# Second projection: who turns the first round's residues, and when the last mix's first chunk is loaded

## The edit

In round 0 the residue copies (`yl` to `ytl`) of even pieces are done by ScalarE and those of odd pieces by VectorE; GpSimd keeps the copies of the high halves, and from round 1 on does both as before. Whoever waited for GpSimd's count also waits for the two new ones. The buffers of the last mix's first chunk (`pa0`, `pb0`) are allocated ahead of the projection, and its `yh`, `yth1` and `ytl1` lie in them. In the last round, after the first store, SyncE waits until these are free and the earlier stores have landed, and loads all of chunk 0 but the blocks of `b_parts` still to be stored; these follow behind the last store. The last mix no longer loads chunk 0.

```diff
@@ mix
+        early = residual is not None
+        pa = [p.pa0 if early and k == 0 else sb(f"pa{k}", [128, KT, N, 2, CH], F16) for k in range(2)]
+        pb = [p.pb0 if early and k == 0 else sb(f"pb{k}", [128, KT, NB, 2, CH, IB], F16) for k in range(2)]
...
-                for piece in range(8):
-                    load(0, 0, piece)
+                if not early:
+                    for piece in range(8):
+                        load(0, 0, piece)
@@ project1
-        yh = [sb(f"yh{k}", [C, UR, 128], F16) for k in range(YR)]
+        HALF = 128 * 128
+        left_over = lambda at, n: p.parts0[:, at:at + n].rearrange("p (r j) -> p r j", j=128)
+        yh = [left_over(2 * HALF + k * UR * 128, UR * 128) for k in range(YR)]
         yl = [sb(f"yl{k}", [C, UR, 128], F16) for k in range(YR)]
-        yth = [sb(f"yth{k}", [C, 128, 128], F16) for k in range(2)]
-        ytl = [sb(f"ytl{k}", [C, 128, 128], F16) for k in range(2)]
+        yth = [sb("yth0", [C, 128, 128], F16), left_over(0, HALF)]
+        ytl = [sb("ytl0", [C, 128, 128], F16), left_over(HALF, HALF)]
...
+        def low_by(v):
+            if v < U:
+                return "act" if v % 2 == 0 else "dve"
+            return "pool"
+        def wait_turned(engine, v):
+            engine.wait_ge(turned, v)
+            for sem, who in ((low_by_act, "act"), (low_by_dve, "dve")):
+                done = sum(low_by(w) == who for w in range(v))
+                if done:
+                    engine.wait_ge(sem, done)
+        def turn_low(engine, copy, sem, v):
+            u = v % U
+            engine.wait_ge(x_lo, v + 1)
+            copy(ytl[(v // U) % 2][:, :, u * UR:(u + 1) * UR],
+                 yl[u % YR][:, :, :].rearrange("p r j -> p j r")).then_inc(sem, 1)
...
+                def load_next_stage(rest):
+                    last = 2 * G
+                    b_of = lambda kt, at: (p.pb0[:, kt, at, :, :, :].rearrange("p b q c i -> p (b q c i)"),
+                                           p.b_parts[0, kt, :, at, :].rearrange("p b n -> p (b n)"))
+                    if rest:
+                        jobs = [b_of(KT - 1, slice(last, p.NB))]
+                    else:
+                        jobs = [b_of(kt, slice(0, p.NB)) for kt in range(KT - 1)] + [b_of(KT - 1, slice(0, last))]
+                        for z in range(4):
+                            at = slice(z * (p.NB // 4), (z + 1) * (p.NB // 4))
+                            jobs.append((p.pa0[:, :, at.start * IB:at.stop * IB, :, :].rearrange("p t i q c -> p t (i q c)"),
+                                         p.a_parts[0, :, :, at, :].rearrange("t p b n -> p t (b n)")))
+                    for dst, src in jobs:
+                        sp.dma_start(dst, src).then_inc(p.mix1_loaded[0], 16)
...
+                        if q == SQUARES and s == 1:
+                            sp.wait_ge(projected, first_batch(q))
+                            wait_turned(sp, SQUARES * U)
+                            for pair in range(first_batch(q) // (2 * B) - SR, first_batch(q) // (2 * B)):
+                                sp.wait_ge(stored[pair % SR], 16 * (pair // SR + 1))
+                            load_next_stage(False)
                 for k in range(SR):
                     sp.wait_ge(stored[k], 16 * (SQUARES * G // SR))
+                load_next_stage(True)
... ScalarE, behind the eviction of each batch
+                            if not right and m == 0:
+                                turn_low(act, lambda to, of: act.activation(to, of, ACT.Copy), low_by_act, 2 * s)
... VectorE, behind the subtraction of each batch
+                            if not right and m == 2:
+                                turn_low(dve, dve.tensor_copy, low_by_dve, 2 * s + 1)
```

More of the change, by code:

```diff
@@ L715, in mix @@
         sb = lambda n, s, d: ctx.enter_context(nc.sbuf_tensor(name + n, s, d))
-        pa = [sb(f"pa{k}", [128, KT, N, 2, CH], F16) for k in range(2)]
-        pb = [sb(f"pb{k}", [128, KT, NB, 2, CH, IB], F16) for k in range(2)]
+        early = residual is not None
+        pa = [p.pa0 if early and k == 0 else sb(f"pa{k}", [128, KT, N, 2, CH], F16) for k in range(2)]
+        pb = [p.pb0 if early and k == 0 else sb(f"pb{k}", [128, KT, NB, 2, CH, IB], F16) for k in range(2)]
         OR = 4
@@ L723, in mix @@
                 for k in range(2)]
-        loaded = [p.sem(f"{name}_parts_loaded{k}") for k in range(2)]
+        loaded = p.mix1_loaded if early else [p.sem(f"{name}_parts_loaded{k}") for k in range(2)]
         mixed = p.sem(f"{name}_mixed")
@@ L1251, in project1 @@
         turned = p.sem("sq_turned")
+        low_by_act = p.sem("sq_low_turned_by_act")
+        low_by_dve = p.sem("sq_low_turned_by_dve")
         projected = p.sem("sq_projected")
@@ L1336, in body @@
                         if r and g == 0:
-                            pe.wait_ge(turned, q * U)
+                            wait_turned(pe, q * U)
                         for m in range(B):
@@ L1363, in turn @@
                     at = slice(u * UR, (u + 1) * UR)
+                    alone = low_by(q * U + u) != "pool"
                     pool.wait_ge(x_hi, q * U + (u + 1))
                     pool.sem_inc(turning, 1)
[L1366 to L1369, removed]
+                    copy = pool.tensor_copy(yth[k][:, :, at], yh[u % YR][:, :, :].rearrange("p r j -> p j r"))
+                    if not alone:
+                        pool.wait_ge(x_lo, q * U + (u + 1))
+                        pool.sem_inc(turning, 1)
+                        copy = pool.tensor_copy(ytl[k][:, :, at], yl[u % YR][:, :, :].rearrange("p r j -> p j r"))
+                    copy.then_inc(turned, 1)
                 def body(q, k, left, right):
@@ L1384, in split @@
                     if v >= YR:
-                        act.wait_ge(turned, q * U + u - (YR - 1))
+                        wait_turned(act, v - (YR - 1))
                     act.activation(yh[u % YR][:, :, :], x[v % XR][:, :, :], ACT.Copy, scale=p.st1[:, 0:1]).then_inc(x_hi, 1)
@@ L1508, in build @@
             join0(nc, p, io)
+        p.parts0 = sb("parts0", [128, 2 * KT * N * 2 * CH], F16)
+        half = KT * N * 2 * CH
+        p.pa0 = p.parts0[:, 0:half].rearrange("p (t i q c) -> p t i q c", t=KT, i=N, q=2)
+        p.pb0 = p.parts0[:, half:2 * half].rearrange("p (t b q c i) -> p t b q c i", t=KT, b=p.NB, q=2, c=CH)
+        p.mix1_loaded = [p.sem(f"mix1_parts_loaded{k}") for k in range(2)]
         project1(nc, p)
```

## The program it belongs to

```
pair  = groupnorm(x1)                                     # x1: result of the first layer
left  = einsum('bikd,ed->bike', pair, Wa) + ba
right = einsum('bkjd,ed->bkje', pair, Wb) + bb
out   = x1 + pair + einsum('bikd,bkjd->bijd', left, right)   # one 384x384 product per channel d
```

## The kernel as it stood

| what | value |
|---|---|
| median of the timed runs | 4302.11 us |
| the profiled execution's own time | 4307.13 us |
| its span | 4305.4 us |
| granted TensorE clock, mean | 0.952 |
| TensorE busy | 3601.4 us (84%) |
| VectorE busy | 2875.2 us (67%) |
| ScalarE busy | 2474.9 us (57%) |
| GpSimd busy | 2395.8 us (56%) |
| DMA share, tenths, last eight of 40 slices | 8 9 9 9 9 9 9 8 |
| moved in the last eight slices | 296, 402, 406, 406, 407, 405, 404, 333 GB/s |
| TensorE idle before L814 (both mixes), ended by the DMA of the parts | 236.3 us |
| chunk pieces `mix_pb`, `mix_pa` | 1152 KB each, 10.3 and 12.9 us to landing |

### One profiled run, no edit

How to read it: one execution, slowest core, us unless ns; L and a number is a source line. 1 busy time by engine, 2 the same in 40 slices (tenths; PEclk the granted TensorE clock), 3 DMA queues, 4 the chain that set the end, 5 groups by cost and what they waited for, 6 DMA issues and landing times. The chain is left out here.

```text
span 4305.4 us, 83894 instructions
## 1 busy us (share of the span) xinstructions
PE 3601.4 (84%) x29669; PEld 2922.1 (68%) x29669; DVE 2875.2 (67%) x5124; ACT 2474.9 (57%) x3849; POOL 2395.8 (56%) x1223
## 2 busy tenths in 40 slices
PE   6995999999998799997688888767777767887887
PEld 3554888888887688886344444457777765676666
DVE  7985777777776466667788888768888862222222
ACT  5874777777776455554566666546666642222222
POOL 1114666666665455554688888799999940000000
PEclk9997999999999899998899999989999988998899
DMA  7774898989887999995888888579999989999998
GB/s 245 266 256 161 289 315 285 317 292 309 299 290 218 365 373 384 382 380 216 312 324 323 324 324 321 220 224 328 325 329 327 327 296 402 406 406 407 405 404 333
DMA packets 959421, 1367.90 MB, mean 318 GB/s; under 512 B 25082, under 2 KB 817076, under 8 KB 953140
## 3 DMA queue, kind: packets, MB, share of 16 engines
q1 hardware_dynamic: 959284, 1366.01, 89.9%
HBM read 834.48 MB, written 531.44 MB: 317 GB/s over the span
## 5 line engine op out<-in xcount | busy, mean ns | idle before, releaser
L814 PE MATMUL mix_bank<-mix_pb,mix_pa 128*128 128x384 f16 x2304 | 771.0, 335 | 236.3 <-DMA mix_pa<-a_parts 236.3
L815 PE MATMUL mix_bank<-mix_pb,mix_pa 128*128 128x384 f16 x2304 | 769.0, 334 | 0.0
L816 PE MATMUL mix_bank<-mix_pb,mix_pa 128*128 128x384 f16 x2304 | 768.7, 334 | 0.0
L643 PE MATMUL zset<-const_rows,pj_rt 128*128 128x256 f16 x2304 | 628.7, 273 | 45.1 <-DMA pj_rt<-norm_rows 45.1
L1352 PE MATMUL sqbank<-kap,half_ones 128*128 128x128 f16 x2304 | 512.7, 223 | 180.1 <-DVE sq_stage L1419 137.7
L645 PE MATMUL zset<-wh,pj_yh 128*128 128x256 f16 x2304 | 628.8, 273 | 0.0
L646 PE MATMUL zset<-wl,pj_yh 128*128 128x256 f16 x2304 | 628.7, 273 | 0.0
L647 PE MATMUL zset<-wh,pj_yl 128*128 128x256 f16 x2304 | 628.6, 273 | 0.0
L910 DVE SCALAR_TENSOR_TENSOR mix_o<-mix_bank,mix_res 128x384 f32<-128x384 f32 x384 | 206.5, 555 | 565.1 <-PE mix_bank L816 401.3
L697 DVE SCALAR_TENSOR_TENSOR zset<-zset,pj_sig 128x512 f32<-128x512 f32 x576 | 401.9, 699 | 267.6 <-ACT pj_sig L669 267.6
L814 PEld LDWEIGHTS mix_bank<-mix_pb,mix_pa 128*128 128x128 f16 x2304 | 332.5, 144 | 300.9 <-issue 241.8
(11 more groups left out here) (228 smaller groups left out, 10071.9 us busy)
## 6 DMA issues: line engine op xcount, KB each, us to landing
mix_pb<-b_parts SPq DMA_DIRECT2D x128, 1152.0 KB, 10.3
mix_pa<-a_parts SPq DMA_DIRECT2D x128, 1152.0 KB, 12.9
x_rows<-in_x SPq DMA_DIRECT2D x24, 3072.0 KB, 14.9
r_rows<-r_full SPq DMA_DIRECT2D x24, 3072.0 KB, 18.8
a_parts<-pj_stage_a SPq DMA_DIRECT2D x72, 1024.0 KB, 5.2
b_parts<-pj_stage_b SPq DMA_DIRECT2D x72, 1024.0 KB, 9.0
ab_sum<-mix_o SPq DMA_DIRECT2D x128, 576.0 KB, 7.8
join_x<-in_x SPq DMA_DIRECT2D x96, 768.0 KB
```

Of the source, the lines that this page charges most:

```text
L643: pe.matmul(dst, lhsT=rt[k][:, t0 // QT, kt * 128:(kt + 1) * 128], rhs=p.const_rows[:, u, w], start=True, stop=False)
L814: pe.matmul(dst, lhsT=a_hi, rhs=b_hi, start=(kt == 0), stop=False)
L815: pe.matmul(dst, lhsT=a_hi, rhs=b_lo, start=False, stop=False)
L816: last = pe.matmul(dst, lhsT=a_lo, rhs=b_hi, start=False, stop=(kt == KT - 1))
```

## Forecast, written ahead of the run

The prediction took GpSimd's copies to bound the projection's first round, then ScalarE and VectorE, and DMA the last mix. 4302 - 14 (first round) - 9 (handover) = 4279 us, 8 times in 10 between 4264 and 4292.

## Timing with the edit

Run time stayed within half a per cent, down by 0.19%.

The changed kernel takes 4292.83 us (median of 20 runs, 4283.06 to 4300.37) against 4301.43 us for the kernel before (20 runs, 4293.65 to 4307.46): ratio 0.9981, 95% interval 0.9974 to 0.9987, that is 8.6 us less. The forecast was 4279 us with a range of 4264 to 4292; the way was right, the size less than half of it.

What follows compares the result with a forecast made beforehand.

Steps and rivals of the forecast that it cites:

- 14 us for the first round: Second projection's first round: eight two-piece steps take some 68 us in place of 77, with shorter splits and lead; 14 us gained.
- 9 us for the handover: Projection's last round into last mix: early load fills some 8 us of idle DMA time, mix starts with chunk nearly complete; 9 us.
- the price of the moved copies: First round: a residue copy on ScalarE or VectorE was assumed to cost about a ScalarE split, 1.15 us; no row had one.
- GpSimd in the first round: Projection's first round before the change: GpSimd sets the pace with two turning copies a piece, pieces 4.84 us apart.
- a loop of about 8.5 us: First round: a two-piece step through ScalarE and VectorE, with two handovers, takes about 8.5 us against 9.68.
- eight shorter steps: First round: eight two-piece steps of about 8.5 us take some 68 us in place of 77.
- shorter splits: First round: VectorE's splits, 1.84 us in the loop, should be shorter beside an idler GpSimd; no separate size given.
- a head start of GpSimd: First round: a lead of four pieces helps towards the 14 us; no separate size given.
- Later rounds keep their GpSimd pace and only start earlier: Projection's rounds after the first: GpSimd still sets their pace, so they only begin earlier; no further gain counted.
- the 24 us of the whole load: Handover: the whole load's time for 9.4 MB moved ahead, refused as the gain because only filled idle DMA time pays.
- The strongest way to the slower side: First round: copies take ScalarE and VectorE 2.97 us, loop over 12 us, some 20 us lost; kernel about 4313 us.

## Review

### Why the prediction was right about the way and wrong about the size

**What happened.** The kernel became 8.6 us faster (4301.43 to 4292.83 us), where 23 us were forecast: 14 us for the first round, whose residue copies went from GpSimd to ScalarE and VectorE, and 9 us for the handover to the mix, whose first chunk is loaded early. The step that failed first is the price of the moved copies, and it is the main cause of the missing part. ScalarE needs 1.96 us and VectorE 2.21 us for a residue copy, both were put at 1.15 us. VectorE's own work is 1.05 us, close to what was put for it; what was put at nothing is its wait for the copy that GpSimd still runs, as the two engines exclude each other there. ScalarE's 1.96 us are its own time: it took as long when GpSimd's copies were short. A step of the first round, two pieces, takes 9.18 us against 9.57 before. With GpSimd's own copies of that round cut to 4 of 128 columns, VectorE's copy fell to 1.05 us, the step to 8.01 us, and the whole projection ended 8.4 us earlier. Part of that, 3.8 us, comes before the first store, where VectorE's splits no longer wait for GpSimd's copies either. The traced stages give 7.5 us for the projection and 4.2 us for the handover, 3 us more together than the timed runs; that remainder is not explained.

**The limit before: GpSimd in the first round.** The forecast held GpSimd's two copies a piece for the limit, and said that without the residue copies a step would close a loop of about 8.5 us. Right for the first round. The loop through ScalarE and VectorE (two splits, two evictions and a copy there; a split, a subtraction and a copy here) is the one the trace shows, with ScalarE's splits waiting 28.1 us for VectorE's copy. The step that failed is its size: with 1.96 and 2.21 us in place of twice 1.15 the loop is 1.9 us longer, and only the shorter split (1.28 us beside an idler GpSimd, put at 1.84) and other small terms took part of that back.

**The 14 us of the first round.** The forecast took them from eight shorter steps, shorter splits and a head start of GpSimd. Mis-sized, and put in the wrong place. From the projection's first load to its fourth store the change costs 1.2 us: the four steps between the first and the third store save 0.4 us each, but the start loses 2.1 us (first store 33.3 instead of 31.2 us after the first load, with a ScalarE split that waits 4.6 us for VectorE) and the last pair of steps another 0.7 us (19.9 instead of 19.2 us from the third store to the fourth), where GpSimd's and VectorE's copies meet. The projection gains 7.5 us all the same, 8.7 us after that store. GpSimd enters the second round 72.3 instead of 85.3 us after the first load, but can use its lead of 13 us only to a small part: it meets VectorE's copies and splits there, and at the next round it waits 4.5 us until TensorE has read the buffer it is to fill. What the lead gives is 1.9 us where the second round starts (four of ScalarE's splits come 2.0 to 3.5 us apart instead of 4.8, for they need not wait for GpSimd) and 2.5 us around the start of the third (two VectorE splits take 1.27 instead of 2.5 us while GpSimd stands). The largest part, 4.4 us, comes at the end, where the forecast had put nothing: before, TensorE waited 3.6 us for GpSimd's last copy and then ran 5.3 us at the lower clock level (granted clock 0.50); now it waits 1.7 us and stays at 1.00. That the change gained at all in the projection is in good part owed to this, and not to the shorter steps that were forecast.

**"Later rounds keep their GpSimd pace and only start earlier".** The pace stayed, 4.84 us a piece, but it is not GpSimd's alone. Its two copies take about 1.95 us each when nobody is in the way, together 3.9 us; the rest is a wait for VectorE's split. With GpSimd's copies cut short from the third round on, the split fell from 2.53 to 1.28 us and the last eviction came 30.8 us earlier, until DMA set the pace at 345 GB/s. The Trainium skill ("SBUF — State Buffer", section "SBUF: two separate sides") describes a port pair that VectorE and GpSimd share and that one instruction holds to its end. The traces agree with that for the split, which has two inputs in SBUF: a GpSimd copy that starts during it lasts 2.99 instead of 1.95 us.

**The 9 us of the handover.** The forecast took them from the DMA time that stood idle in the last round. Right that the mix is limited by DMA (741.1 us from its first product to the end, 740.9 before) and that a moved load pays only by filling idle DMA time; the 24 us of the whole load were rightly refused. The step that failed is that all idle time was taken as in reach. Measured are 4.2 us (35.0 to 30.8 us from the projection's last eviction to the mix's first product). The emptiest 10 us, with a DMA share of 0.55, stayed at 0.55 when the early load was added alone, for the load cannot be issued before the buffers are free and the earlier stores have landed. They went up to 0.92 when the copies were moved alone: that hole was made by TensorE's wait and low clock, and what closing it is worth lies in the projection's 4.4 us. The gap between the last store and the last piece of the chunk stayed too. From the issue of the last pieces to the first product it now takes 3.9 instead of 26.3 us (22.4 saved), but from the last eviction to that issue 26.9 instead of 8.7 us, because the last stores queue behind the load (18.2 given back; a store takes 19.0 us to land in place of 8.0). With only half the load moved, 3.1 of the 4.2 us remained.

**The strongest way to the slower side** was that the copies would be as slow as GpSimd's, 2.97 us, the loop 12 us and the kernel 4313 us. The copies came out about half-way between that and the forecast, the loop, at 9.18 us, nearer to the forecast.

### What to carry to other kernels

When work is moved from GpSimd to VectorE beside what stays on GpSimd, count both engines as one for the operations that were seen to wait (the split and the turned copy, not the subtraction): the moved copy also waits for the one that remains, and 1.05 us of work took 2.21 us. Put a price on a moved copy from a row of that engine with that access, type and operation: ScalarE's 1.96 us had been put at 1.15 us after a straight split, and no run here shows which of the three makes the difference. When a transfer is moved forward to fill idle DMA time, find the earliest moment at which its buffers and sources allow it, and count only the idle time behind that moment; what it pushes back in the queue comes off the gain. And look at what made an idle stretch: here the other half of the change closed the emptiest one by itself.

### What the runs showed of the hardware that was not expected

- VectorE's turned f16 copy, one input in SBUF, waited for a running GpSimd copy as the split with two inputs does: 2.21 us with it, 1.05 us without. The other way round, a GpSimd copy of 32 elements a partition took 0.23 us alone and 1.25 us when it started beside a VectorE split.
- VectorE's subtraction, with one input in SBUF and the other in a bank of TensorE's products, did not wait: 0.68 us beside a running GpSimd copy.
- After a wait of 3.56 us TensorE ran 5.3 us at a granted clock of 0.50 before it was back at 1.00; after one of 1.68 us at the same place it stayed at 1.00.
- The same turned copy of 128 x 1024 f16 takes 1.05 us on VectorE and 1.96 us on ScalarE, while ScalarE's straight split of as many elements takes 1.15 us.
- A DMA share of 1.04 at 327 GB/s was not full: with the engines out of the way, the same loads and stores went at 345 GB/s and a share of 1.10.
